# Routing laid out by the room of each macro step, Newton steps on GpSimd, a shared last tile with gate and up in one product

**Profile.** The page is one execution under the profiler, slowest core; times in us unless marked ns, Lnnn a source line. Parts: engine busy times, 40 slices in busy tenths (PEclk is TensorE's granted clock), DMA queues, the critical chain, the costliest instruction groups (busy, mean ns, idle before and its releaser), DMA issues. The chain is left out here.

```text
span 2019.0 us, 25745 instructions
## 1 busy us (share of the span) xinstructions
PE 1921.7 (95%) x7936; PEld 823.9 (41%) x7936; DVE 1682.1 (83%) x2625; ACT 1240.4 (61%) x1867; POOL 1615.6 (80%) x1527
## 2 busy tenths in 40 slices
PE   6999998989999999999999999999999999999999
PEld 3444343434434434344344433433434334334444
DVE  4635889899998898999999999899998999987533
ACT  4435676766766667666666766676657666664322
POOL 3646888898888888888888989788898898888454
PEclk9999999999999999999999999999999999999999
DMA  6001100210020002100110012000200121010000
GB/s 243 1 1 37 37 22 21 66 24 22 17 65 25 22 21 60 36 22 21 42 52 19 22 37 53 27 22 22 63 25 18 32 63 27 22 29 8 1 6 6
DMA packets 43337, 68.45 MB, mean 34 GB/s; under 512 B 13632, under 2 KB 14400, under 8 KB 42816
## 3 DMA queue, kind: packets, MB, share of 16 engines
q1 hardware_dynamic: 43200, 66.82, 12.2%
HBM read 45.80 MB, written 4.19 MB: 25 GB/s over the span
## 5 line engine op out<-in xcount | busy, mean ns | idle before, releaser
L989 POOL TENSOR_TENSOR hid<-hid,rw 128x512 f32<-128x512 f32 x704 | 894.7, 1283 | 178.5 <-DVE hid L870 143.8
L699 ACT ACTIVATE silu_g<-bank 128x512 f32<-128x512 f32 x736 | 426.5, 597 | 630.4 <-PE bank L431 620.3
L431 PE MATMUL bank<-hid,wd 128*128 128x512 f32 x1472 | 757.7, 599 | 9.0 <-POOL hid L989 8.0
L1000 POOL TENSOR_TENSOR arena<-arena 128x512 f32<-128x512 f32 x512 | 653.8, 1278 | 125.8 <-DVE arena L898 52.4
L870 DVE SCALAR_TENSOR_TENSOR hid<-bank,silu_g 128x512 f32<-128x512 f32 x736 | 489.5, 681 | 253.7 <-PE bank L431 160.1
L431 PE MATMUL bank<-xh,wu_high 128*128 128x512 f16 x1472 | 440.4, 381 | 60.3 <-DVE hid L870 57.0
L431 PE MATMUL bank<-xh,wg_high 128*128 128x512 f16 x1472 | 441.6, 382 | 12.5 <-ACT silu_g L699 9.0
L888 DVE TENSOR_TENSOR bank<-bank,arena 128x512 f32<-128x512 f32 x512 | 355.3, 694 | 28.6 <-PE bank L431 22.9
L898 DVE TENSOR_TENSOR_SCAN arena<-arena,carry,bank 128x512 f32<-128x512 f32 x256 | 327.7, 1280 | 9.0
L431 PEld LDWEIGHTS bank<-hid,wd 128*128 128x128 f32 x1472 | 274.6, 191 | 144.2 <-issue 37.8
L692 ACT ACTIVATE arena<-arena,a_neg 128x512 f32<-128x512 f32 x512 | 327.5, 711 | 1.2
(11 more groups left out here) (100 smaller groups left out, 843.9 us busy)
## 6 DMA issues: line engine op xcount, KB each, us to landing
arena<-bc_rows SPq DMA_DIRECT2D x512, 64.0 KB, 2.1
arena<-m_sq SPq DMA_DIRECT2D x128, 64.0 KB, 2.0
arena<-m_cent SPq DMA_DIRECT2D x128, 64.0 KB, 2.0
arena<-weights_in SPq DMA_DIRECT2D x11, 512.0 KB, 11.2
wd<-wd_in SPq DMA_DIRECT2D x2, 1472.0 KB, 12.3
bc_rows<-bc_sb SPq DMA_DIRECT2D x8, 256.0 KB, 2.3
out<-x SPq DMA_DIRECT2D x8, 256.0 KB, 2.1
x<-x_in SPq DMA_DIRECT2D x1, 1792.0 KB, 20.0
```

The lines of the kernel that those rows point to most:

```text
L431: return pe.matmul(dst, lhsT, rhs, start=start, stop=stop)
L699: act.activation(silu_g[:, t % S_RING * BLK:(t % S_RING + 1) * BLK], bank[:, at(("g", t)), :], ACT.Silu, scale=1.0 / WS).then_inc(s_silu, 1)
L989: pool.tensor_tensor(h, h, rw[:, j % 2 * BLK:(j % 2 + 1) * BLK], ALU.mult).then_inc(s_hid, 1)
L1000: pool.tensor_tensor(s, s, c_row[u % C_RING], ALU.mult).then_inc(s_term, 1)
```

**Timings so far.**

- time, median of 3: 2017.19 us (2014.99 to 2018.11)
- profiled execution, its own time: 2020.74 us
- span of the profile: 2019.0 us
- busy over the span: PE 1921.7 (95%), DVE 1682.1 (83%), ACT 1240.4 (61%), POOL 1615.6 (80%)
- busy from 500 to 1000 us (macro steps): PE 476.9, DVE 460.7, ACT 338.6, POOL 428.5 of 500 us
- busy from 1900 to 2019 us (no mixer): PE 115.7, DVE 38.0, ACT 31.4, POOL 62.0 of 119 us
- granted TensorE clock: 0.995

**Computes.**

```python
x = x + 0.5 * ffn(layernorm(x))      # ffn: 64 experts, inner 88, top 8 of 4 of 8 groups, + shared MLP of 176 rows
x = x + mamba(layernorm(x))          # up to 2 x 128, conv of 3 taps, scan over 64 states, down
x = x + 0.5 * ffn(layernorm(x))

def _route(x, gate_w, gate_bias):    # scores = sigmoid(logits); choice = scores + bias
    ...                              # best 4 groups by the sum of their top 2, then top 8 experts, weights normed, x 2.5
def _mlp(x, gw, uw, dw):
    return silu(x @ gw.T) * (x @ uw.T) @ dw.T
def step(h, inputs):                 # mixer
    h = dA_t * h + dBx_t             # dA = exp(delta * A), 128 channels x 64 states
    y_t = einsum('bdn,n->bd', h, C_t)
```

**Change tried.** The last shared tile has 48 rows of gate in its first half and now 48 rows of up in its second half, so that one set of three products makes both; silu moves the first half to the second half's partitions, and the down product reads 64 partitions. The Newton steps of both layer norms go from VectorE (three operations) to GpSimd (four). The logits get a buffer of their own, and each job's mean, variance and scores are made about a job earlier; the routing's 23 steps are then laid into macro steps by an estimate of each one's room on VectorE, in pieces at slot 0 and, with five slots, slot 3 of the step. CONV is put at slot 3 or 4 of a five-slot step or slot 4.

```diff
--- before.py
+++ after.py
@@ -89,58 +89,65 @@
     return min(s for s in EXPONENTIALS if s >= slot)
 
 
-
-SKIPS, MIXES = {}, {}
+PREPARE, MIXER, SKIPS, MIXES = {}, {}, {}, {}
+LENGTH_ON_DVE = {}
+PRODUCTS = {}
+
+
+def put(table, slot, *what):
+    table.setdefault(slot, []).append(what)
+    return slot
+
+
+def longer(slot, length):
+
+    if slot in IN_MACRO:
+        m = IN_MACRO[slot][0]
+        LENGTH_ON_DVE[m] = LENGTH_ON_DVE.get(m, 0) + length
+    return slot
+
+
+
 for _n in range(NBLK):
     _at = macro_start(SETS * (_n + 1))
-    SKIPS[_at + (2 if _at < LAST_SLOT else 1)] = _n
-    MIXES[product_at(_at + (6 if _at < LAST_SLOT else 3))] = _n
+    SKIPS[longer(_at + (2 if _at < LAST_SLOT else 1), 74)] = _n
+    MIXES[longer(product_at(_at + (6 if _at < LAST_SLOT else 3)), 73)] = _n
 MIXED_AT = {_n: _at for _at, _n in MIXES.items()}
+
 
 
 
 
 MEAN, VAR, RSTD, SCALE, SPLIT, TANH, ROUTE, ROWS_OUT = range(8)
 FIRST_STEPS = (MEAN, VAR, SCALE)
-
-
-
 ROUTE_STEPS = 23
-PARTS = (((0, 0, 3, True),), ((0, 3, 7, True),), ((0, 7, 12, True), (2, 12, 13, False), (3, 13, 14, False)),
-         ((0, 14, 16, True), (2, 16, 17, False), (3, 17, 18, False)), ((0, 18, 20, True),), ((0, 20, 23, True),))
-LAST_PARTS = tuple(((0, *part, False),) for part in ((0, 7), (7, 13), (13, 16), (16, 18), (18, 23)))
-PREPARE = {}
-
-
-def prepare_at(slot, *what):
-    PREPARE.setdefault(slot, []).append(what)
-    return slot
-
-
-
-for _slot, *_part in ((0, 0, 7), (1, 7, 13), (2, 13, 16), (3, 16, 18), (4, 18, ROUTE_STEPS)):
-    prepare_at(_slot, 0, ROUTE, *_part, False)
-prepare_at(5, 0, ROWS_OUT)
+LAST_PARTS = ((0, 7), (7, 13), (13, 16), (16, 18), (18, 23))
+ROUTED = {0: 5}
+for _slot, _part in enumerate(LAST_PARTS):
+    put(PREPARE, _slot, 0, ROUTE, *_part, False)
+put(PREPARE, ROUTED[0], 0, ROWS_OUT)
+SPLITS, SCORED = {0: 0}, {0: 0}
 for _j in range(1, NJOBS):
     _layer, _blk = JOBS[_j]
     _last = _j == NJOBS - 1
-    _at = max((_j - 1) * TILES + {1: 7, 2: 0}.get(_j, -4), MIXED_AT[_blk] + 2 if _layer else 0)
-    _at = prepare_at(product_at(_at), _j, MEAN)
-    _at = prepare_at(product_at(_at + 2), _j, VAR)
-    _exp = prepare_at(exponentials_at(_at + 1), _j, RSTD)
-    _at = prepare_at(product_at(_exp + 2), _j, SCALE)
-    prepare_at(_at + 3, _j, SPLIT)
-    prepare_at(_exp + 3, _j, TANH)
-    _starts = range(_exp + 3, SLOTS) if _last else [s for s in GAPS if s >= _exp + 4]
-    for _start, _parts in zip(_starts, LAST_PARTS if _last else PARTS):
-        for _behind, *_part in _parts:
-            _at = prepare_at(_start + _behind, _j, ROUTE, *_part)
-    _at = prepare_at(product_at(_at + 2), _j, ROWS_OUT)
-    assert _at < _j * TILES, (_j, _at)
+    if not _last:
+        ROUTED[_j] = next(s for s in range(_j * TILES - 4, 0, -1) if s not in TAKEN and
+                          IN_MACRO.get(s, (0, 2, 5))[1:] in ((2, 4), (2, 5)))
+        TAKEN.add(put(PREPARE, ROUTED[_j], _j, ROWS_OUT))
+    _at = max(SPLITS[_j - 1] + 3, ROUTED[_j - 1] - 10, 7, MIXED_AT[_blk] + 2 if _layer else 0)
+    _at = put(PREPARE, product_at(_at), _j, MEAN)
+    _at = put(PREPARE, product_at(_at + (2 if _j < NJOBS - 2 else 1)), _j, VAR)
+    _exp = put(PREPARE, exponentials_at(max(_at + 1, ROUTED[_j - 1] - 2)), _j, RSTD)
+    SCORED[_j] = put(PREPARE, _exp + 3, _j, TANH)
+    _at = longer(put(PREPARE, product_at(_exp + 2), _j, SCALE), 70)
+    SPLITS[_j] = put(PREPARE, max(_at + 3, (_j - 1) * TILES + 1), _j, SPLIT)
+    longer((_j + 1) * TILES + LAG - 1, 68)
+for _slot, _part in enumerate(LAST_PARTS, SCORED[NJOBS - 1]):
+    _at = put(PREPARE, _slot, NJOBS - 1, ROUTE, *_part, False)
+ROUTED[NJOBS - 1] = put(PREPARE, product_at(_at + 2), NJOBS - 1, ROWS_OUT)
 
 
 LN_MEAN, LN_VAR, LN_RSTD, LN_SPREAD, LEFT, RIGHT, TAP, CONV, CONV_X, DELTA, BC, EXPS = range(12)
-MIXER = {}
 for _n in range(NBLK):
     if _n == 0:
         _steps = {LN_MEAN: 50, LN_VAR: 52, LN_RSTD: EXTRA["first block"], LN_SPREAD: 56, LEFT: 58, RIGHT: 58, TAP: 58,
@@ -154,13 +161,59 @@
         _steps[LEFT] = product_at(_steps[LN_SPREAD] + 2)
         _steps[RIGHT] = product_at(_steps[LEFT] + 1)
         _steps[TAP] = _steps[RIGHT]
-        _steps[CONV] = _steps[TAP] + 1
+        _steps[CONV] = next(s for s in range(_steps[TAP] + 1, SLOTS) if IN_MACRO[s][1:] in ((3, 5), (4, 5)))
         _steps[CONV_X] = _steps[CONV] + 3
         _steps[DELTA] = product_at(_steps[CONV_X] + 1)
         _steps[BC] = product_at(_steps[DELTA] + 1)
         _steps[EXPS] = exponentials_at(max(macro_start(SETS * (_n - 1) + 12), _steps[BC] + 1))
+    for _s, _length in ((LN_SPREAD, 70), (CONV, 180), (BC, 76)):
+        longer(_steps[_s], _length)
     for _s, _at in _steps.items():
-        MIXER.setdefault(_at, []).append((_n, _s))
+        put(MIXER, _at, _n, _s)
+
+
+
+
+
+ROUTE_LENGTHS = [43, 20, 20, *[26] * 4, *[22] * 4, 22, 40, 60, 20, 42, 65, 90, 44, 42, 18, 18, 43]
+NO_PORT = (12, 13, 16, 17)
+
+
+def room(m):
+    n = macro_start(m + 1) - macro_start(m)
+    own = sum(s in TAKEN for s in range(macro_start(m), macro_start(m + 1)))
+    return 147 * n + 95 * own - 650 - LENGTH_ON_DVE.get(m, 0)
+
+
+def pieces(first, last, share):
+
+
+    laid, at = [], 0
+    for m in range(MACROS):
+        n = macro_start(m + 1) - macro_start(m)
+        left = share * room(m)
+        for behind, most in ((0, 100 * max(1, share)), (3, 140 if n == 5 or share > 1 else 0)):
+            end, most = at, min(left, most if first <= macro_start(m) + behind <= last else 0)
+            while end < ROUTE_STEPS and sum(ROUTE_LENGTHS[at:end + 1]) <= most:
+                end += 1
+            if end > at:
+                laid.append((macro_start(m) + behind, at, end))
+                left -= sum(ROUTE_LENGTHS[at:end])
+                at = end
+    return laid if at == ROUTE_STEPS else None
+
+
+for _j in range(1, NJOBS - 1):
+    if _j == 1:
+        _laid = [(18 + 4 * k, *_part) for k, _part in enumerate(LAST_PARTS)]
+    elif _j == 2:
+        _laid = [(SCORED[2] + 3 + 3 * k, *_part) for k, _part in enumerate(
+            ((0, 3), (3, 7), (7, 12), (12, 14), (14, 16), (16, 18), (18, 20), (20, 23)))]
+    else:
+        _laid = next(filter(None, (pieces(SCORED[_j] + 1, ROUTED[_j] - 2, share / 20) for share in range(8, 200))))
+    for _at, *_part in _laid:
+        put(PREPARE, _at, _j, ROUTE, *_part, not all(k in NO_PORT for k in range(*_part)))
+    assert _laid[-1][0] < ROUTED[_j] < _j * TILES - 2
 
 
 def downs_at(slot):
@@ -231,12 +284,13 @@
         NE = SUB * EXPERTS
         NG = SUB * GROUPS
         route = sb("route", [P, 4 * NE + NG * 12])
-        logits, score, choice, rest = [route[:, k * NE:(k + 1) * NE] for k in range(4)]
+        top, score, choice, rest = [route[:, k * NE:(k + 1) * NE] for k in range(4)]
         hi4, lo4 = [route[:, 4 * NE + k * NG * 4:4 * NE + (k + 1) * NG * 4] for k in range(2)]
         mn, ml = [route[:, 4 * NE + 8 * NG + k * NG * 2:4 * NE + 8 * NG + (k + 1) * NG * 2] for k in range(2)]
-        top8, gleft, gmask = [logits[:, a * SUB:b * SUB] for a, b in ((0, 16), (16, 28), (28, 36))]
+        top8, gleft, gmask = [top[:, a * SUB:b * SUB] for a, b in ((0, 16), (16, 28), (28, 36))]
         top8 = top8.rearrange("p (k t e) -> p k t e", k=2, t=SUB)
         gleft = gleft.rearrange("p (t g) -> p t g", t=SUB)
+        logits = sb("logits", [P, NE])
         gscore = sb("gscore", [P, SUB, GPAD])
         denom = sb("denom", [P, SUB])
         f_log, f_rstd, f_var, x_log, x_rstd, x_var = [sb(name, [P, SUB]) for name in (
@@ -317,8 +371,11 @@
         for step in FIRST_STEPS:
             job_products(0, step)
         for t in range(SLOTS):
-            product(("g", t), s_silu, t + 1)
-            product(("u", t), s_prod, t + 1)
+            if t % TILES < TILES - 1:
+                product(("g", t), s_silu, t + 1)
+                product(("u", t), s_prod, t + 1)
+            else:
+                product(("g", t), s_prod, t + 1)
             for j, step, *_ in PREPARE.get(t, ()):
                 job_products(j, step)
             for n, step in MIXER.get(t, ()):
@@ -510,7 +567,7 @@
                     pe.wait_ge(s_wlo, 2 * (i // QUAD + 1))
                 if i == 0:
                     pe.wait_ge(s_xlo, j + 1)
-                for w, name, ready in ((wg, "g", s_g), (wu, "u", s_u)):
+                for w, name, ready in ((wg, "g", s_g), (wu, "u", s_u))[0:2 if i < TILES - 1 else 1]:
                     dst = free_bank((name, t))
                     wh, wl = [half[:, i * P:(i + 1) * P] for half in w]
                     mm(dst, wh, hi, True, False)
@@ -525,7 +582,8 @@
                     pe.wait_ge(s_prod, t + 1)
                 if i == 0 and j:
                     pe.wait_ge(s_xadd, j)
-                mm(Y_FFN, wd[:, i * P:(i + 1) * P], hid[:, t % H_RING * BLK:(t % H_RING + 1) * BLK],
+                rows = slice(0 if i < TILES - 1 else P // 2, P)
+                mm(Y_FFN, wd[rows, i * P:(i + 1) * P], hid[rows, t % H_RING * BLK:(t % H_RING + 1) * BLK],
```

(71 more changed lines are left out.)

**After the run.** The edit hardly moved the run time (-0.43%).

The changed kernel takes 2008.33 us (median of 5 runs, 2004.92 to 2010.34) against 2016.4 us before (median of 5); the ratio is 0.9957, with a 95% interval of 0.9944 to 0.9970. It is 0.43% faster, some 8.7 us, where 31 us were forecast. The profiled execution took 2010.34 us, its span is 2008.5 us and the granted clock 0.995, as before.

A forecast was written before the change was run, and what follows sets the result against it. TensorE alone was taken to set the pace without the mixer, TensorE and VectorE holding each other in macro steps. Terms 10 + 12 + 9 = 31 us off 2017.2 us gave 1986 us, range 1964 to 2008 us.

The forecast's parts named there:

- the second term: In macro steps, Newton steps leave VectorE for GpSimd; half of some 25 us counted, 12 us gained.
- the third term: In macro steps, routing by room cuts VectorE's long stretches that make TensorE stand; a fifth of some 45 us, 9 us.
- strongest way to the slower side: GpSimd late with weighting and terms, down and fold products stand; 48 us over 32 macro steps, 2034 us; slower 0.10.
- The first term: On TensorE, one set of up products fewer in each of 16 jobs, 0.64 us each: 10.3 us, counted as 10.
- The direction: Whole kernel: faster by over 0.2% at 0.85, within 0.2% at 0.05, slower by over 0.2% at 0.10.
- that reading: In macro steps TensorE and VectorE hold each other (57.0 and 160.1 us), so work taken from either counts in part.

**Why the prediction was right in its direction and wrong in its size.**

The prediction said faster, by 31 us: 10 us for one set of up products fewer per job on TensorE, 12 us for the Newton steps taken off VectorE, and 9 us for routing laid by the room of each macro step, counted on the waits that the other two leave. The time fell by 8.7 us. Put one on the other in that order, the ratios to the kernel before are 0.9975 with the shared tile, 1.0007 with the Newton steps on GpSimd as well and 0.9957 with the new placing, so the terms are about -5.0, +6.5 and -10.1 us. In the order tile, placing, Newton the ratios are 0.9975, 0.9985 and 0.9957, so the terms are about -5.0, +2.0 and -5.6 us, and the +2.0 is not clear of noise (0.9965 to 0.9984 against 0.9976 to 0.9994). The second and the third term do not add up by themselves: what the move of the Newton steps is worth differs by 12 us between the two placings.

**The main cause: the second term, the Newton steps, 12 us forecast.** This is the step that failed. It took half of VectorE's time for the steps as a gain and put nothing for what TensorE would wait on GpSimd, since GpSimd was idle a seventh of the stage. In the old placing not even the sign holds: with the Newton steps alone moved the kernel took 2024.21 us, 6.7 us more than before, and moved on top of the shared tile they took it from 2011.92 to 2018.72 us. In the prediction's own order this is 18.5 of the 22.3 us that are missing. TensorE's waits show the cause. With the steps alone moved, those for VectorE's product fell by 7.4 us (57.0 to 49.6), as was meant, but those for rstd rose by 14.4 us (1.5 to 15.9). In two macro steps the Newton steps stood on GpSimd behind a wait for rows from DRAM and two terms of the scan, and TensorE waited 3.90 and 3.40 us for rstd. In the new placing, with the steps put back on VectorE the changed kernel took 2014.15 us, so there the move brings 5.6 us: the waits for the product are 9.1 us less (48.2 to 39.1) and those for rstd only 4.8 us more (1.5 to 6.3). The two sums of waits, +7.0 and -4.3 us, stand beside +6.7 and -5.6 us measured. The Newton steps of the two jobs with the long waits are three macro steps earlier in the changed kernel; no run moved these alone.

VectorE's time was no measure of the gain either. The rows of the Newton steps before add up to 26.2 us, a mean of 1.1 us for three operations that take 0.14, 0.17 and 0.16 us in one undisturbed place. With the steps gone VectorE's busy time fell by 24.2 us in the old placing (1682.1 to 1657.9) and by 17.2 us in the new one (1690.6 to 1673.4), and TensorE's waits for its product by 7.4 and 9.1 us. The forecast's strongest way to the slower side named GpSimd being late, but only as late weightings and terms; the rstd is what was late.

**The third term: routing by room, 9 us forecast.** In the prediction's order the size came, 10.1 us, and so did the wait that it named: from the old placing to the new one, with shared tile and the Newton steps on GpSimd in both, TensorE's waits for VectorE's product fell from 48.5 to 39.1 us. That the whole is close to 9 us is in part luck. The waits for rstd fell by 8.9 us, which only undoes a part of what the second term had cost, and the waits for x at the start of a job rose by 7.5 us and those for silu by 2.1 us. With the Newton steps on VectorE the same placing brought nothing that the intervals show (2011.92 against 2014.15 us). The wait for x, 8.0 us against 0.7 us before, is a cost of the new placing that the prediction put at nothing; it is there with the old six parts of routing as well (8.0 us), and which part of the placing makes it stays open.

With the routing laid in the six parts of before and everything else as changed the kernel took 2015.31 us, so the pieces by room bring 7 us. They move time between steps more than they remove any. Against the six parts, the 50 steps of 4 slots became 0.60 us shorter (11.82 to 11.22 us, with 0.94 us less routing) and the 78 steps of 5 slots 0.34 us longer (13.50 to 13.84 us, with 0.81 us more routing), which is 30 us won and 26.5 us lost. VectorE's timeline of one short and of one long step of the changed kernel (start us, us; nothing idle before an operation):

```profile
1478.06 0.68 DVE L939 TENSOR_TENSOR bank<-bank,arena 128x512 f32<-128x512 f32 x1
...
1487.39 0.67 DVE L920 SCALAR_TENSOR_TENSOR hid<-bank,silu_g 128x512 f32<-128x512 f32 x1
1487.97 0.69 DVE L939 TENSOR_TENSOR bank<-bank,arena 128x512 f32<-128x512 f32 x1
```

```profile
1555.32 0.69 DVE L939 TENSOR_TENSOR bank<-bank,arena 128x512 f32<-128x512 f32 x1
...
1559.64 2.09 DVE L836 TENSOR_TENSOR route<-route 128x128 f32<-128x128 f32 x4
...
1567.72 3.08 DVE L836 TENSOR_TENSOR route<-route 128x64 f32<-128x64 f32 x6
1570.83 0.74 DVE L896 SCALAR_TENSOR_TENSOR bs<-bank,vecs,bs 64x512 f16<-64x512 f32 x1
1571.61 0.69 DVE L920 SCALAR_TENSOR_TENSOR hid<-bank,silu_g 128x512 f32<-128x512 f32 x1
1572.21 0.69 DVE L939 TENSOR_TENSOR bank<-bank,arena 128x512 f32<-128x512 f32 x1
```

The first step holds no routing and takes 9.91 us (12.21 us before, with 3.1 us of routing); the second holds 5.3 us of it and takes 16.89 us (14.12 us before, with none, but with Newton steps and 1.34 us of idle time), with VectorE busy throughout.

The new places cost VectorE time: its busy time is 1673.4 us with the pieces by room and 1656.5 us with the six parts, for the same instructions. Six small routing operations in the fourth slot of the long step above take 3.08 us together, where the 176 operations of their kind have a median of 226 ns each: one of them takes 1.17 us from 1568.87 us on, and GpSimd runs a multiplication of the scan for 1.27 us from 1568.70 us on. The Trainium skill, in "SBUF — State Buffer", section "SBUF: two separate sides", says that VectorE operations with two SBUF inputs and GpSimd operations share a pair of ports that one of them holds for its whole instruction while the other blocks; the stretched operations agree with that, though no run here took the ports apart.

What the pieces by room win is in part TensorE's clock. In the trace with the six parts the granted clock is 0.50 in six short stretches that each follow a wait of TensorE for VectorE's product, of 1.99 to 2.68 us; in the changed kernel's there are three, behind waits of 2.06 to 2.31 us. Over all runs of the two kernels the mean granted clock is 0.9937 and 0.9956; an estimate that lets the time follow the clock makes that 3.8 of the 7 us.

**The first term: the shared tile, 10.3 us forecast.** It was mis-sized, as half of it came: with the shared tile alone changed the kernel took 2011.92 us, 5.0 us less. The forecast's 0.64 us for one set of up products per job is right, and can be read again behind the mixer. Left out was the down product over 64 partitions, which costs TensorE mostly 0.29 us more, some 4 us in 16 jobs; with a down product over all partitions the kernel took 2010.29 us, which leans that way but does not settle it. The granted clock is lower here too, 0.9954 in the mean of those runs against 0.9966 for the kernel before, by the same estimate 2.4 us. That TensorE does not end last everywhere in the macro steps, so that part of what it saves is not seen there, is likely but was not measured.

**What was right.** The direction, and that TensorE waits for VectorE's product in the macro steps, so that work taken from VectorE counts in part: the half of it that was assumed measured as about a fifth in one placing and as a loss in the other. The other half of that reading was off. The 160.1 us that VectorE's product stands behind TensorE are those of the whole execution; between 200 and 1840 us, in the macro steps, they are 8.5 us, and there it stands 67.0 us behind silu.

**What to carry to other kernels.**

Before moving a small operation to an engine because it is idle for a share of the time, read what that engine waits for just ahead of the new place: here TensorE waited up to 3.90 us for four operations of 0.20 us, since GpSimd works in order and stood for a transfer ahead of them. Price a change of placing step by step, not by total busy time: here time left 50 short steps and came back in 78 long ones, and little remained. And try parts on each other as well as alone, since the same move cost 6.7 us in one placing and brought 5.6 us in the other; terms that act on the same waits have no size of their own.

**What the hardware showed that was not expected.**

A float32 product of 512 columns over 64 partitions, standing between products over 128, was slower than one over 128: 0.31 + 1.06 us between starts instead of 0.22 + 0.86 us. The 1.06 us stand at all 15 places compared in the changed kernel; the 0.31 us at 12 of them, and 0.52 us at the other three. TensorE's weight loads after, around it (start us, us, idle before in brackets):

```profile
1908.85 0.10 PEld L488 LDWEIGHTS bank<-xh,wu_low 128*128 128x128 f16 x1
1909.37 0.29 PEld L488 LDWEIGHTS bank<-hid,wd 64*128 64x128 f32 x2 [0.42 <-issue]
1910.42 0.11 PEld L488 LDWEIGHTS bank<-xh,wg_high 128*128 128x128 f16 x2 [0.76 <-issue]
```

With 128 partitions the load of the down weights follows 0.22 us behind the load ahead of it; here it starts 0.52 us behind and together with its own matmul, and so does the load that follows it. The Trainium skill, in "TensorE: Matmul & The Clock Gate", section "Step-by-step: what each phase is for", says that weight loads are pulled ahead of running matmuls when the row groups don't conflict or the load goes to the background buffer, and that the row count does not matter for the timing of the load; at the change between 64 and 128 rows this trace shows no such pull-ahead and 0.29 us more, and the measurement decides.

TensorE's granted clock fell to 0.50, 1.2 of 2.4 GHz, behind waits of a few microseconds inside an execution whose mean is 0.995: in the kernel with the Newton steps alone moved behind waits of 3.90 and 3.40 us for rstd, and in the changed kernel behind three waits of 2.06 to 2.31 us for VectorE's product. A float32 down product behind the 3.40 us wait has 1.92 us in its record, where 1.02 us is the length at the full clock. Not every wait of that length had this behind it: one of 2.07 us in the kernel with the old six parts did not.
